# A graph network kernel: eight dense batches in place of six, four attribute buffers, and scores formed already turned

**Trace summary.** How to read it: one execution, slowest core, us unless ns; L and a number is a source line. 1 busy time by engine, 2 the same in 40 slices (tenths; PEclk the granted TensorE clock), 3 DMA queues, 4 the chain that set the end, 5 groups by cost and what they waited for, 6 DMA issues and landing times.

```text
span 2333.1 us, 50307 instructions
## 1 busy us (share of the span) xinstructions
PE 1938.0 (83%) x14480; PEld 1533.5 (66%) x14480; DVE 1224.8 (52%) x2833; ACT 840.4 (36%) x1993; POOL 1444.7 (62%) x1514
## 2 busy tenths in 40 slices
PE   4488888888897888755899999999999999999704
PEld 3366656666665666544678878878878788788603
DVE  9955352443435243254556655655656556566336
ACT  0155252333424233233334434434434344444113
POOL 1177776667676676325777777777777777774010
PEclk9979999999898998977899999999999999999557
DMA  3257666667675656514655555656655565564002
GB/s 88 73 165 193 196 177 182 179 175 191 167 200 168 179 177 172 153 48 130 177 159 165 163 160 158 164 154 165 164 150 163 154 167 161 155 164 125 1 0 59
DMA packets 260402, 346.55 MB, mean 149 GB/s; under 512 B 81588, under 2 KB 133748, under 8 KB 260148
## 3 DMA queue, kind: packets, MB, share of 16 engines
q1 hardware_dynamic: 215348, 251.63, 36.3%
q0 software_dynamic: 44800, 91.84, 17.2%
HBM read 277.22 MB, written 65.88 MB: 147 GB/s over the span
## 4 chain that ended last, share of the span: by engine, by line
PE 55%; DMA 12%; DVE 12%; issue 7%; POOL 4%; SPq 4%; DVEq 3%; ACT 2%; POOLq 1%; ACTq 0%
DMA attr<-in_attrT 8%; PE psum L812 7%; PE psum L795 7%; PE psum L798 6%; PE psum L804 6%; PE psum L814 4%; PE psum L686 4%; PE psum L725 4%; POOL gath L566 4%; PE psum L695 3%; PE psum L789 3%; PE psum L708 3%; PE psum L786 2%; DMA dst_row<-in_dst_row 2%; DVE mrad L1203 2%
## 5 line engine op out<-in xcount | busy, mean ns | idle before, releaser
L566 POOL DMA_INDIRECT gath<-ms_tab,src_i x784 | 789.1, 1006 | 253.3 <-issue 228.2
L566 POOL DMA_INDIRECT gath<-g_tab,src_i x616 | 603.1, 979 | 351.7 <-issue 176.1
L1018 ACT ACTIVATE pre<-psum,b_alpha 128x512 f32<-128x512 f32 x196 | 134.7, 687 | 505.4 <-PE psum L795 505.4
L1203 DVE SCALAR_TENSOR_TENSOR mrad<-psum,b,ea_row 128x512 f32<-128x512 f32 x196 | 147.0, 750 | 271.5 <-PE psum L686 271.3
L798 PEld LDWEIGHTS psum<-w_value,msg 128*128 128x128 f32 x1568 | 217.8, 201 | 100.1 <-issue 100.1
L1354 DVE TENSOR_SCALAR hotT<-dst_row,win_iota 128x512 bf16<-128x512 int32 x198 | 101.6, 513 | 254.3 <-DMA dst_row<-in_dst_row 253.7
L795 PE MATMUL psum<-msg,w_alpha 128*128 128x512 f32 x392 | 227.0, 662 | 0.0
L812 PE MATMUL psum<-onehot,wval 128*128 128x64 f32 x1568 | 212.1, 281 | 13.3 <-ACT acc L1011 8.9
L695 PE MATMUL psum<-attr,w_bd 128*128 128x128 f32 x784 | 143.9, 310 | 90.9 <-DMA attr<-in_attrT 90.1
L725 PE MATMUL psum<-counts,g_parts 128*128 128x364 bf16 x882 | 213.4, 325 | 5.7 <-DVE gcn_acc L1218 5.4
L798 PE MATMUL psum<-w_value,msg 128*128 128x128 f32 x1568 | 217.6, 284 | 0.0
(11 more groups left out here) (244 smaller groups left out, 3017.3 us busy)
## 6 DMA issues: line engine op xcount, KB each, us to landing
dst_row<-in_dst_row SPq DMA_DIRECT2D x198, 256.0 KB
ea_row<-in_ea_row SPq DMA_DIRECT2D x196, 256.0 KB
rad_tab<-mrad SPq DMA_DIRECT2D x196, 256.0 KB
mrad<-rad_tab SPq DMA_DIRECT2D x196, 256.0 KB
attr<-in_attrT SPq DMA_DIRECT2D x196, 64.0 KB
gath<-ms_tab,src_i POOLq DMA_INDIRECT x784
gath<-g_tab,src_i POOLq DMA_INDIRECT x616
md_hm<-md_tab SPq DMA_DIRECT2D x196, 32.0 KB
```

Of the source, the lines that this page charges most:

```text
L566: pool.indirect_dma_start(gath[:, n % R, t, :], None, tab, bass.IndirectOffsetOnAxis(src_i[:, at:at + 1], 0)).then_inc(sems[n % R], 16)
L1018: af(pre[:, 1 - j, :], ps[:, 2, :], ACT.Identity, bias=b_alpha[:])
L1203: stt(halves(mrad[:, j, :]), ps[:, 3:5, 0:2 * P], b3[:], halves(ea_row[:, j, :]), ALU.add, ALU.mult).then_inc(s_rad, 1)
```

**Timings so far.**

| stretch of the span | TensorE busy | VectorE busy | ScalarE busy | GpSimd busy | granted clock |
|---|---|---|---|---|---|
| 120 to 220 (100), pass 1 begins | 84.41 | 56.12 | 57.77 | 77.45 | 0.84 |
| 220 to 540 (320), pass 1 | 277.00 | 128.89 | 106.26 | 227.56 | 0.93 |
| 540 to 860 (320), pass 1 | 277.20 | 131.42 | 110.86 | 219.75 | 0.92 |
| 980 to 990 (10), pass 1 ends | 1.08 | 2.96 | 0.95 | 0.00 | 0.73 |
| 1300 to 1600 (300), pass 2 | 288.12 | 176.51 | 124.20 | 229.64 | 0.97 |
| 1600 to 1900 (300), pass 2 | 288.75 | 178.20 | 124.19 | 223.02 | 0.98 |

**Task.**

```python
# layer 0
norm = deg_inv_sqrt[src] * ew * deg_inv_sqrt[dst]
out = segment_sum(norm[:, None] * h[src], dst)            # h = x @ W
# layer 1
message = (msg_src[edge_src] + msg_dst[edge_dst]) * edge_attr * radial_mlp(edge_scalars)
message = message @ w_sep + b_sep                         # 8 heads x (16 alpha + 16 value)
score = einsum('ehk,ahk->eh', smooth_leaky_relu(alpha), alpha_dot)
att = segment_softmax(score, edge_dst)
out = segment_sum(value * att, edge_dst) @ w_proj + b_proj
```

**Modification.** Eight dense batches, 224 tiles, so pass 1 has 140 steps. Dense work is laid out by a plan that levels estimated costs from step 10 to 8 steps before the end; a batch's additions follow its last product, four a step. Attribute loads have four buffers. The score product has the head weights as the stationary side, shifted by group, and accumulates all 14 groups into one bank as (group and head) x edges, in two banks by turns; the copy and the turning go.

```diff
-DB, BT, SPAN = 6, 28, 13
+DB, BT, SPAN = 8, 28, 13
-OFF1, COUNT_STEPS, SUM_STEPS = 10, 9, 15
+OFF1, END1 = 10, 8
+MLP_COST, COUNT_COST, PIECE_COST, ADDS = 1.3, 1.0, 0.16, 4
...
-            attr = sbuf("attr", [P, 2, P], f32, st)
+            attr = sbuf("attr", [P, 4, P], f32, st)
...
+        def plan_dense():
+            items, adds = ([[] for _ in range(S1)] for _ in range(2))
+            work = [w for b in range(DB) for w in [(COUNT_COST, "count", b * BT + i) for i in range(BT)]
+                    + [(PIECE_COST, "sum", (b, i)) for i in range(PIECES)]]
+            steps = range(OFF1, S1 - END1)
+            mlp = [len(radial_groups(n)) * MLP_COST for n in range(S1)]
+            level = (sum(cost for cost, _, _ in work) + sum(mlp[n] for n in steps)) / len(steps)
+            n, left = OFF1, level - mlp[OFF1]
+            for cost, kind, item in work:
+                while left < cost / 2 and n < S1 - END1 - 1:
+                    n += 1
+                    left += level - mlp[n]
+                items[n].append((kind, item))
+                left -= cost
+                if kind == "sum" and item[1] == PIECES - 1:
+                    for i in range(BT):
+                        adds[min(n + 1 + i // ADDS, S1 - 1)].append(item[0] * BT + i)
+            return items, adds
...
+            for j in range(4):
+                load_attr(j, j)
             for j in range(2):
-                load_attr(j, j)
                 load_ea(j, j)
-            with sp.Fori(0, NG // 2 - 1) as q:
-                for j in range(2):
-                    sp.wait_ge(s_l1, q * 2 + (j + 1))
-                    load_attr(q * 2 + (j + 2), j)
-                    store1(q * 2 + j, j)
-                    load_ea(q * 2 + (j + 2), j)
+            with sp.Fori(0, NG // 4 - 1) as q:
+                for j in range(4):
+                    sp.wait_ge(s_l1, q * 4 + (j + 1))
+                    load_attr(q * 4 + (j + 4), j)
+                    store1(q * 4 + j, j % 2)
+                    load_ea(q * 4 + (j + 2), j % 2)
...
-            def score_of(g, k, j):
+            def score_of(g, k, j, odd):
                 pe.wait_ge(s_u, g + 1)
-                for t in range(TPG):
-                    last = mm(ps[:, 4, ds(k * (TPG * H) + t * H, H)], act_a[:, j, t * P:t * P + P], a_dot[:],
-                              start=True, stop=True)
-                last.then_inc(s_sc, 1)
+                mm(ps[0:GPS * H, score_bank(odd), :], a_rows[:, (GPS - 1 - k) * H:(2 * GPS - 1 - k) * H], act_a[:, j, :],
+                   start=k == 0, stop=k == GPS - 1).then_inc(s_sc, 1)
...
-                if sm == 1:
-                    pe.wait_ge(s_sccopy, b)
-                    for t in range(TPG):
-                        last = nc.tensor.transpose(ps[0:GPS * H, 7, t * P:t * P + P], scores[:, t, :], ident[:])
-                    last.then_inc(s_turn, 1)
...
-                if sm == 1:
-                    dve.wait_ge(s_sc, b * GPS)
-                    V.tensor_copy(scores[:].rearrange("p t (g h) -> p g t h", g=GPS),
-                                  ps[:, 4, 0:GPS * TPG * H].rearrange("p (g t h) -> p g t h", g=GPS, t=TPG)).then_inc(s_sccopy, 1)
```

More of the change, by code:

```diff
@@ L57 @@
 PIECES = 3 * NB
-OFF1, COUNT_STEPS, SUM_STEPS = 10, 9, 15
-assert DG * TPG == DT and OFF1 + DB * (COUNT_STEPS + SUM_STEPS) <= S1 and BT * SPAN <= 512
+OFF1, END1 = 10, 8
+MLP_COST, COUNT_COST, PIECE_COST, ADDS = 1.3, 1.0, 0.16, 4
+assert DG * TPG == DT and BT * SPAN <= 512
 assert HOLD == LAG - 1 and LAG % 2 == 0 and 4 <= LAG - GPS < 6
@@ L130, in build @@
         w_value = sbuf("w_value", [P, P], f32)
-        a_dot = sbuf("a_dot", [P, H], f32)
+        a_rows = sbuf("a_rows", [P, (2 * GPS - 1) * H], f32)
         w_proj = sbuf("w_proj", [P, C], f32)
@@ L221, in build @@
             wval = sbuf("wval", [P, 2, GE], f32, st)
-            scores = sbuf("scores", [P, TPG, GPS * H], f32, st)
             seg_row = sbuf("seg_row", [GPS * H, GE], i32, st)
@@ L244, in build @@
         s_g1 = [sem(f"s_pass1_rows_{j}") for j in range(4)]
-        s_in1, s_ea = ([sem(f"s_{n}_{j}") for j in range(2)] for n in ("features_loaded", "edge_weights_loaded"))
+        s_in1 = [sem(f"s_features_loaded_{j}") for j in range(4)]
+        s_ea = [sem(f"s_edge_weights_loaded_{j}") for j in range(2)]
         s_st1 = [sem(f"s_radial_stored_{j}") for j in range(2)]
@@ L260, in build @@
         s_v, s_agg, s_accd = sem("s_weighted"), sem("s_aggregated"), sem("s_accumulated")
-        s_seg, s_sccopy, s_turn, s_shift, s_exp, s_back, s_p = (sem(n) for n in (
-            "s_segment_rows", "s_scores_copied", "s_scores_turned", "s_shifted", "s_exp", "s_p_turned", "s_p"))
+        s_seg, s_shift, s_exp, s_back, s_p = (sem(n) for n in (
+            "s_segment_rows", "s_shifted", "s_exp", "s_p_turned", "s_p"))
         s_mx, s_mxe, s_me, s_tot, s_wb = (sem(n) for n in (
@@ L303, in build @@
         placed += [(w2_bd[FC * t:FC * t + FC, FC * t:FC * t + FC], a["fc_w2"]) for t in range(2)]
-        placed += [(a_dot[K * h:K * h + K, h:h + 1], a["alpha_dot"][K * h:K * h + K, :]) for h in range(H)]
+        placed += [(a_rows[K * h:K * h + K, (GPS - 1) * H + h:(GPS - 1) * H + h + 1], a["alpha_dot"][K * h:K * h + K, :]) for h in range(H)]
         N_IN = 16 * (len(loads) + len(placed))
@@ L335, in node_rows, with count_tiles, added_tiles, beside @@
+        dense_items, dense_adds = plan_dense()
+        def count_tiles(step):
+            return [item for kind, item in dense_items[step] if kind == "count"] if step < S1 else []
+        def added_tiles(step):
+            return dense_adds[step]
+        def beside(step):
+            return spread_over(dense_items[step], 3 * len(radial_groups(step)) + 1)
         def node_rows(tab, c):
@@ L369, in all_steps4, with superblock @@
         def all_steps4(eng, step):
-            def superblock(b, quad, shift, x, sep, sc, val, sm, count=GPS):
-                for k in range(count):
+            def superblock(b, quad, shift, x, sep, sc, val, sm):
+                for k in range(GPS):
                     step(b, k, k // 2, k % 2, quad + (shift + k) // 4, (shift + k) % 4,
-                         x, k >= sep, k >= sc, k >= val, k if k < sm else None)
+                         x, k >= sep, k >= sc, k >= val, k if k < sm else None, shift // GPS)
             superblock(0, 0, 0, True, 1, 2, GPS, 0)
@@ L380, in all_steps4, with score_bank @@
             for k in range(LAG):
-                step(NSB, k, k // 2, k % 2, 0, 0, False, k < 1, k < 2, True, k if k < 6 else None)
+                step(NSB, k, k // 2, k % 2, 0, 0, False, k < 1, k < 2, True, k if k < 6 else None, NSB % 2)
+        def score_bank(odd):
+            return 7 if odd else 4
         def place_of(k):
@@ L411, in store1 @@
                 sp.dma_start(rad_tab[ds(g, 1), :, :], mrad[:, j, :]).then_inc(s_st1[j], 16)
+            for j in range(4):
+                load_attr(j, j)
             for j in range(2):
-                load_attr(j, j)
                 load_ea(j, j)
-            with sp.Fori(0, NG // 2 - 1) as q:
-                for j in range(2):
-                    sp.wait_ge(s_l1, q * 2 + (j + 1))
-                    load_attr(q * 2 + (j + 2), j)
-                    store1(q * 2 + j, j)
-                    load_ea(q * 2 + (j + 2), j)
-            for j in range(2):
-                store1(NG - 2 + j, j)
+            with sp.Fori(0, NG // 4 - 1) as q:
[4 more added lines that the diff above has]
+                    load_ea(q * 4 + (j + 2), j % 2)
+            for g in range(NG - 4, NG):
+                store1(g, g % 2)
+                if g + 2 < NG:
+                    load_ea(g + 2, g % 2)
             sp.dma_start(md_tab[NP:NW], zeros[:]).then_inc(s_padded, 16)
@@ L536, in _ @@
         def _(pool):
-            for m in (w1_bd, w2_bd, a_dot, ident, marks, sel):
+            for m in (w1_bd, w2_bd, a_rows, ident, marks, sel):
                 nc.gpsimd.memset(m[:], 0.0)
@@ L689, in l1 @@
             def l1(g):
-                j = g % 2
-                pe.wait_ge(s_in1[j], g // 2 * 16 + 16)
+                j = g % 4
+                pe.wait_ge(s_in1[j], g // 4 * 16 + 16)
                 if g:
@@ L734, in _ @@
                 work.append((window_sums, n))
-                beside = [(count, (t,)) for t in count_tiles(n)] + [(dense_sum, bi) for bi in sum_pieces(n)]
-                for (do, arg), more in zip(work, spread_over(beside, len(work))):
+                for (do, arg), more in zip(work, beside(n)):
                     if arg >= 0:
                         do(arg)
-                    for part, args in more:
-                        part(*args)
+                    for kind, item in more:
+                        if kind == "count":
+                            count(item)
+                        else:
+                            dense_sum(*item)
             l3(NG - 1)
@@ L816, in agg_of, with step4 @@
                 last.then_inc(s_agg, 1)
```

(31 more changed lines are left out.)

**After the run.** The edit cost 0.8% of the run time.

The changed kernel takes 2343.56 us (median of 14 runs, 2331.1 to 2355.71); the kernel before, run beside it, 2326.89 us. The ratio is 1.008, with a 95% interval of 1.0059 to 1.0101: 0.8% slower, where 2% faster was forecast. The profiled execution has a span of 2339.1 us, 6 us above that of before; the medians differ by 17, since the profiled execution of before (2334.72 us) was longer than any of its 14 timed ones.

A forecast was written before the change was run, and what follows sets the result against it. The prediction took the gathers as pass 1's nearest limit before the change and TensorE after it, with TensorE 96% busy in pass 2. Sum: 2320.7 - 25 - 10 - 12 = 2274 us, range 2235 to 2312.

The forecast's parts named there:

- At 96% busy pass 1 takes 850 us: Pass 1: TensorE needs about 817 us and becomes the limit; 850 us in place of about 875, 25 us less.
- The way to the other side: Pass 1: count buffer binds count steps; TensorE 87% busy, pass 940 us, kernel about 2365 us; chance of slower 0.08.
- Removing the attribute waits: Pass 1: four attribute buffers remove nearly all of TensorE's load waits, some 90 us over the pass.
- The gathers saved: Pass 1: 14 steps of gathers go, 56 gathers at 1.26 us each, 70 us of GpSimd.
- The additions behind the pass: After pass 1: the last batch's additions no longer stand behind it, about 10 us gained.
- The new scores: Pass 2: a new score product replaces the old scores and their turning; 0 to 25 us gained, 12 in the middle.

**Why the prediction was wrong.**

**The main cause.** The change is slower because eight batches pack about 3.6 counts and four additions of dense columns into the same steps, and such a step took 7.37 us, where four gathers need 5.0. There were 49 of them, and with 216 of the 224 additions left out they took 5.32 us: 100 us in all. VectorE sets this time, working through its instructions in the program's order. An addition of 13 columns is 0.17 us busy but mostly 0.85 us from start to start: between two of them VectorE's queue reads the column's number into a register and waits for the addition before. Four of them stand ahead of the window's addition, which frees the one PSUM bank of the window sums, and so ahead of the next step's product of the MLP with the edge weights, which TensorE waits for too. With the same additions made two a step from a copy in SBUF, the kernel took 2256.1 us, 0.9735 of the kernel before; as changed it takes 1.008 of it. With six batches and the additions as the change has them it took 2236.5 us, 0.9636.

**"At 96% busy pass 1 takes 850 us": this step failed.** The forecast added two batches to TensorE's work, took TensorE as the one limit and had no term for VectorE, whose four additions a step it put at nothing. TensorE's busy time in pass 1 rose from 746.4 to 794.7 us, less than the 74 us forecast, and yet pass 1 grew by 36 us, to 908 counted from 108 us on, with TensorE 87.5% busy. The limit is not the same in all steps: those with counts and additions wait for VectorE, those with products alone are TensorE's at 6.3 us (busy 50.5 of 52 us in one such stretch), and neither can fill the other's gaps, because all engines go through the steps in order. An average of busy shares over the pass hid this; VectorE shows 44% there (400.9 of 908 us).

**The way to the other side named the right state and the wrong engine.** It had TensorE at 87% busy, because of the one count buffer between TensorE and ScalarE; that the measured share, 87.5%, is almost the same is luck. With 216 of the 224 additions left out, that buffer's wait was 38.9 us, against 34.2 us as changed, and the kernel was 4% faster. Its time, 2365 us, was too long because the busy time it divided was too large.

**Removing the attribute waits: right.** Some 90 us less waiting was forecast. Four attribute buffers alone, in the kernel before, brought 2260.2 us, 0.9741, which is 60 us less. In the changed kernel the steps bound by VectorE used this gain up.

**The gathers saved: worth nothing here.** 70 us of GpSimd's time went, but once the attribute waits are gone and the additions spread, a step beside a dense batch takes 5.6 us with counts and 6.4 us with products, both above the gathers' 5.0. Taking a gather out of a pass that is no longer bound by gathers makes room for nothing. This fits the 1.2% that two more batches cost even with spread additions (2256.1 us against 2233.7 with six); what within it costs how much was not tested.

**TensorE's clock went down with it.** In a stretch of counts of the changed kernel, 51 us long and TensorE 80% busy, the granted clock was 0.82, partly at 1.2 GHz; the same counts with spread additions took 39 us at 0.97. Over 220 to 860 us it was 0.92 as changed and 0.99 with spread additions. Within the 51 us, TensorE was busy 8.3 of the 13 us from 277 to 290, and from 290 to 303 the granted clock was 0.70. The Trainium skill, "TensorE: Matmul & The Clock Gate", Part 1, says that TensorE runs at 1.2 GHz after idling and at 2.4 GHz after sustained work. The rows agree: the low clock follows where TensorE stood waiting. Of the 12 us between the two stretches, 5 are idle time of TensorE and 7 are longer busy time for as many instructions (40.9 against 33.8 us). So the crowded additions cost partly through the clock; no run holds the clock and changes the additions alone.

**The smaller terms.** The additions behind the pass gave 23.5 us where 10 was forecast. The new scores gave little where 12 us was the middle: pass 2 went from 1042.6 to 1040.8 us. In the other five runs it took 1033.2 to 1045.6 us with the new scores and 1045.3 with the old, so a gain of a few us is neither shown nor excluded. A product of 512 columns in float32 and its wait cost 1.21 us a group, about what the four narrow products, their wait and the turning had cost together (1.14).

**What to carry to other kernels.**

When a kernel's engines go through fixed steps in order, cost a change per kind of step and per engine, in-order chains included, and not as busy time over the whole pass. A plan that levels the load of one engine should carry the costs of the others too: here tiny operations at addresses read from memory were free in the plan and cost VectorE 0.85 us each, and spreading them over twice as many steps gave back 3.4%. Before taking work from an engine, see that it is the one that waits least in the steps at hand: with the attribute loads mended, the six batches already ran at the gathers' pace, and more of the same trade only moved the limit.

**What the runs showed of the hardware.**

Additions of 128x13 elements at a column read from SBUF into a register, each waiting for the one before, mostly follow each other at 0.85 us on VectorE, five times their busy time of 0.17 us; two register steps of 0.16 and 0.18 us are on the chain between them. Of 168 such pairs in the changed kernel 27 are only 0.4 to 0.5 us apart; why was not looked into. Indirect gathers of 128 rows, nothing holding them, follow each other at 1.27 us, of which 0.97 is busy. A product in float32 with 512 moving columns (158.9 us for 149 groups) takes about as long on TensorE as four products with 8 columns whose weights are 128x128 each (145.2 us for 148 groups): here a narrow output did not make the float32 products cheap, nor did one wide product make them cheaper.
